# Product with B for five of sixteen pairs on GpSimd, rotation ended on GpSimd, first stack turned between the last projections

## The diff under test

In the scan, GpSimd makes the product with B for pairs 1, 4, 7, 10 and 13 of every sixteen (40 of the 128 steps) where it made pairs 3 and 7 of every eight (32 steps). It issues each three steps ahead, where it was four (two for the last pair of a sequence).

In the attention, VectorE makes only the two products with cos and sin; the two operations that combine them go to GpSimd, with two sets of buffers that share memory with the later probabilities. The first group's stack is turned in three pieces: after the projection of tile 6, between the two halves of tile 7, and after tile 7. VectorE copies the pieces out after the rotations of tiles 6, 6 and 7. The fourth piece of weight preparation goes between two of these copies, and the fifth behind the first group's maxima. TensorE waits for the last tile's bank only when group 2 is about to have its maxima taken.

```diff
--- before.py
+++ after.py
@@ -104,10 +104,10 @@
 PER = NS // 2
 NQ = NK * PER
 BQ_ = DC * PER
-POOL_P = (3, 7)
-BY_POOL = [q for q in range(NQ) if q % PER in POOL_P]
-RANK = [sum(p % PER not in POOL_P for p in range(q)) for q in range(NQ + 1)]
-AHEAD = {q - (2 if q % BQ_ == PER - 1 else 4): q for q in BY_POOL}
+POOL_Q = (1, 4, 7, 10, 13)
+BY_POOL = [q for q in range(NQ) if q % (2 * PER) in POOL_Q]
+RANK = [sum(p not in BY_POOL for p in range(q)) for q in range(NQ + 1)]
+AHEAD = {max(q - 3, -1): q for q in BY_POOL}
 LAG = 2
 GATE_U = (9, 10, 11, 13)
 WO_GROUPS = [(0, (0, 1, 2, 3)), (0, (4, 5, 6, 7)), (1, (0, 1, 2, 3)), (1, (4, 5))]
@@ -232,8 +232,8 @@
         BQ = at(o, 768); o += 768
         R = at(o, NT * QK).rearrange("p (i n) -> p i n", i=NT); o += NT * QK
         V1 = at(o, NT * KV * 32).rearrange("p (i k d) -> p i k d", i=NT, k=KV); o += NT * KV * 32
-        QC = at(o, QK).rearrange("p (h d) -> p h d", d=HD); o += QK
-        QS = at(o, QK).rearrange("p (h d) -> p h d", d=HD); o += QK
+        assert o == R0 + 11008
+        o += 2 * BANK
         SKW = TS_ * 5 * KROWS
         SK = at16(o, 2 * SKW).rearrange("p (k t s q d) -> p k t s q d", k=2, t=TS_, s=5, d=HD)
         SKF = at16(o, 2 * SKW).rearrange("p (k t s c) -> p k t s c", k=2, t=TS_, s=5); o += SKW
@@ -241,6 +241,7 @@
         LO = at16(o, TS_ * GC).rearrange("p (t s d) -> p t s d", t=TS_, d=HD); o += TS_ * GC // 2
         QT = at16(o, 4 * 5 * S).rearrange("p (k s t) -> p k s t", k=4, s=5); o += 4 * 5 * S // 2
         PR = at(o, 3 * REP * S).rearrange("p (k j t) -> p k j t", k=3, j=REP); o += 3 * REP * S
+        QCS = at(o - 3 * REP * S, 4 * QK).rearrange("p (k x h d) -> p k x h d", k=2, x=2, d=HD)
         OS = at(o, 2 * S).rearrange("p (k t) -> p k t", k=2); o += 2 * S
         MX = at(o, 32).rearrange("p (k t j) -> p k t j", k=2, t=TS_); o += 32
         MS = at16(o, 64).rearrange("p (k t m j) -> p k t m j", k=2, t=TS_, m=2)
@@ -573,15 +574,10 @@
                 t = i % TS_
                 cos, sin = (const(n)[:, t * HD:t * HD + HD].unsqueeze(1).broadcast_to([P, QK // HD, HD])
                             for n in ("cos", "sin"))
-                if i:
-                    dve.wait_ge(rope_done, i)
-                own.step(V.tensor_tensor(QC, ps, cos, ALU.mult))
-                V.tensor_tensor(QS, ps, sin, ALU.mult).then_inc(rope_read, 1)
-                dve.wait_ge(rope_read, i + 1)
-                r = R[:, i, :].rearrange("p (h d) -> p h d", d=HD)
-                V.tensor_tensor(r[:, :, 0:HD // 2], QC[:, :, 0:HD // 2], QS[:, :, HD // 2:HD], ALU.subtract)
-                V.tensor_tensor(r[:, :, HD // 2:HD], QS[:, :, 0:HD // 2], QC[:, :, HD // 2:HD], ALU.add)\
-                 .then_inc(rope_done, 1)
+                if i >= 2:
+                    dve.wait_ge(rope_done, i - 1)
+                own.step(V.tensor_tensor(QCS[:, i % 2, 0], ps, cos, ALU.mult))
+                V.tensor_tensor(QCS[:, i % 2, 1], ps, sin, ALU.mult).then_inc(rope_read, 1)
 
             def w3_prepare(part):
 
@@ -649,6 +645,15 @@
                     V.tensor_tensor(v, v, AM[:, 0, 3, w * (E // BLK):(w + 1) * (E // BLK)].unsqueeze(2)
                                     .broadcast_to([P, E // BLK, BLK]), ALU.mult).then_inc(nf_v, 1)
 
+            def evac_stack(g, r):
+
+                n = 3 * g + r
+                dve.wait_ge(sk_tr, n + 1)
+                w = 2 if r < 2 else 1
+                V.tensor_copy(QT[0:KROWS, g % 4, 2 * r:2 * r + w, :],
+                              bank(7)[0:KROWS].bitcast(BF16)[:, 0:w * S].rearrange("p (s t) -> p s t", s=w))\
+                 .then_inc(qt_ev, 1)
+
             for i in range(NT):
                 rope(i)
                 if i < 2:
@@ -656,8 +661,12 @@
                 if i == 1:
                     prepare(0)
                     first_tile()
-                if i >= 3:
+                if i == NT - 2:
+                    evac_stack(0, 0)
+                if 3 <= i < NT - 1:
                     w3_prepare(i - 3)
+                if i >= NT - 2:
+                    evac_stack(0, i - NT + 3)
 
             def row_max(g, t, j):
 
@@ -666,15 +675,6 @@
                 n = (g * TS_ + t) * REP + j
                 dve.wait_ge(max_ps, n + 1)
                 V.tensor_reduce(MX[:, g % 2, t, j:j + 1], bank(n % 2), AXX, ALU.max, negate=True).then_inc(max_read, 1)
-
-            def evac_stack(g, r):
-
-                n = 3 * g + r
-                dve.wait_ge(sk_tr, n + 1)
-                w = 2 if r < 2 else 1
-                V.tensor_copy(QT[0:KROWS, g % 4, 2 * r:2 * r + w, :],
-                              bank(7)[0:KROWS].bitcast(BF16)[:, 0:w * S].rearrange("p (s t) -> p s t", s=w))\
-                 .then_inc(qt_ev, 1)
 
             def finish(g):
 
@@ -692,7 +692,9 @@
                 xs = X[:, TS_ * b:TS_ * b + TS_, REP * HD * kv:REP * HD * kv + REP * HD]
                 V.tensor_tensor(xs, xs, TMP.rearrange("p t j d -> p t (j d)"), ALU.add).then_inc(x_attn, 1)
 
-            for n in range(-3, NG + 2):
+            for n in range(-2, NG + 2):
+                if n == -1:
+                    w3_prepare(4)
                 for t in range(TS_):
                     for j in range(REP):
                         if 0 <= n + 2 < NG:
@@ -862,7 +864,7 @@
 
             def times_b(q):
 
-                if q % PER in POOL_P:
+                if q in BY_POOL:
                     return
                 k, p, r = q // PER, q % PER, RANK[q]
                 if k % DC == 0:
@@ -1061,11 +1063,26 @@
                 G_.tensor_tensor(MS[:, g % 2, :, 1, :], MX[:, g % 2], MS[:, g % 2, :, 0, :], ALU.subtract)\
                   .then_inc(ms_ready, 1)
 
+            def rotate(i):
+
+                pool.wait_ge(rope_read, i + 1)
+                qc, qs = QCS[:, i % 2, 0], QCS[:, i % 2, 1]
+                r = R[:, i, :].rearrange("p (h d) -> p h d", d=HD)
+                G_.tensor_tensor(r[:, :, 0:HD // 2], qc[:, :, 0:HD // 2], qs[:, :, HD // 2:HD], ALU.subtract)
+                G_.tensor_tensor(r[:, :, HD // 2:HD], qs[:, :, 0:HD // 2], qc[:, :, HD // 2:HD], ALU.add).then_inc(rope_done, 1)
+
+            for i in range(TS_):
+                rotate(i)
             for part in range(4):
                 stack(0, part)
+            rotate(TS_)
+            for part in range(4):
+                stack(1, part)
+            for i in range(TS_ + 1, NT):
+                rotate(i)
             for n in range(-3, NG + 1):
                 for t in range(TS_):
-                    if n + 4 < NG:
+                    if 2 <= n + 4 < NG:
                         stack(n + 4, t)
                     sums(early(SLOT(n, t)), early(SLOT(n, t) + 1))
                 if 0 <= n + 2 < NG:
@@ -1407,6 +1424,25 @@
                         mm = T.transpose(bank(6 + i % 2)[:, c * P:c * P + P], XN[:, i % 2, c * P:c * P + P], ident)
                     mm.then_inc(ln_tr, 1)
 
+            used = {"mt": 0, "qt": 0, "et": 0}
+
+            def bank7_free():
+
+                for s_, n_ in ((mt_ev, used["mt"]), (qt_ev, used["qt"]), (et_used, used["et"])):
+                    if n_:
+                        pe.wait_ge(s_, n_)
+
+            def turn_stack(g, r):
+                pe.wait_ge(sk_ready, g + 1)
+                bank7_free()
+                used["qt"] += 1
+                dst = bank(7)[0:KROWS].bitcast(BF16)
+                for s in range(2 * r, min(2 * r + 2, 5)):
+                    for t in range(TS_):
+                        c = ((s - 2 * r) * TS_ + t) * P
+                        mm = T.transpose(dst[:, c:c + P], SKF[:, g % 2, t, s, :], identb)
+                mm.then_inc(sk_tr, 1)
+
             pe.wait_ge(ld_const, 16)
             transpose_ln(0, range(TS_))
             pe.wait_ge(ld_qkv, 32)
@@ -1419,28 +1455,16 @@
                     o_ = psum[:, (i % 2) * 2 * BANK + a:(i % 2) * 2 * BANK + a + n]
                     for c in range(EC):
                         mm = T.matmul(o_, XNT[:, c, i * P:i * P + P], WQ[:, c, a:a + n], start=(c == 0), stop=(c == EC - 1))
+                    if i == NT - 1 and a == 0:
+                        turn_stack(0, 1)
                 mm.then_inc(qkv_done, 1)
+                if i == NT - 2:
+                    pe.wait_ge(init_done, 4)
+                    pe.wait_ge(ln_ev, NT)
+                if i >= NT - 2:
+                    turn_stack(0, 2 * (i - NT + 2))
                 if i < TS_:
                     transpose_ln(0, (TS_ + i,))
-
-            used = {"mt": 0, "qt": 0, "et": 0}
-
-            def bank7_free():
-
-                for s_, n_ in ((mt_ev, used["mt"]), (qt_ev, used["qt"]), (et_used, used["et"])):
-                    if n_:
-                        pe.wait_ge(s_, n_)
-
-            def turn_stack(g, r):
-                pe.wait_ge(sk_ready, g + 1)
-                bank7_free()
-                used["qt"] += 1
-                dst = bank(7)[0:KROWS].bitcast(BF16)
-                for s in range(2 * r, min(2 * r + 2, 5)):
-                    for t in range(TS_):
```

(32 more changed lines are left out.)

## The computation

```python
# attention: 32 heads of 16, 8 key heads
q = _rope(xq, cos, sin); k = _rope(xk, cos, sin)      # t1*cos - t2*sin, t1*sin + t2*cos
scores = einsum(q, k) / sqrt(16); probs = softmax(scores); out = einsum(probs, v)
...
# scan over 512 tokens: 1024 channels x 16 states, for each of two sequences
dA = exp(d_t[..., None] * A)
state = dA * state + (d_t * u_t)[..., None] * B_t[:, None, :]
y_t = einsum('bdn,bn->bd', state, C_t)
```

## Baseline

| | before |
|---|---|
| time, median of 3 | 1318.93 us |
| profiled execution, its own time | 1320.02 us |
| its span in the trace | 1318.1 us |
| TensorE (matmul) busy | 1143.0 us, 87% |
| VectorE busy | 1119.0 us, 85% |
| ScalarE busy | 789.3 us, 60% |
| GpSimd busy | 568.2 us, 43% |
| TensorE granted clock, 20 to 62 us | 1.00 |
| the same, 75 to 90 us | 0.50 |

### Profiler output for the unedited kernel

How to read it: one execution, slowest core, us unless ns; L and a number is a source line. 1 busy time by engine, 2 the same in 40 slices (tenths; PEclk the granted TensorE clock), 3 DMA queues, 4 the chain that set the end, 5 groups by cost and what they waited for, 6 DMA issues and landing times. The chain is left out here.

```text
span 1318.1 us, 12081 instructions
## 1 busy us (share of the span) xinstructions
PE 1143.0 (87%) x3696; PEld 486.1 (37%) x3696; DVE 1119.0 (85%) x1290; ACT 789.3 (60%) x981; POOL 568.2 (43%) x448
## 2 busy tenths in 40 slices
PE   6868888888758799998889897889988999998998
PEld 4423333332234344443334332333333333344443
DVE  6877888888899999999867798999999998997311
ACT  1057888888698878898512567656665565543100
POOL 0266566662000000000000078998898999893000
PEclk9958999999889889998899999999999999999999
DMA  7000000000000000011000600100171011011000
GB/s 278 1 1 1 2 2 2 1 2 2 17 16 17 32 16 13 0 49 30 1 18 0 229 36 9 42 8 8 33 247 40 8 58 62 8 32 45 8 24 32
DMA packets 30989, 47.22 MB, mean 36 GB/s; under 512 B 8368, under 2 KB 16816, under 8 KB 30672
## 3 DMA queue, kind: packets, MB, share of 16 engines
q1 hardware_dynamic: 30928, 46.47, 10.4%
HBM read 44.10 MB, written 2.23 MB: 35 GB/s over the span
## 5 line engine op out<-in xcount | busy, mean ns | idle before, releaser
L1111 POOL TENSOR_TENSOR arena<-arena 128x1024 f32<-128x1024 f32 x128 | 300.3, 2360 | 44.1 <-DVE arena L888 43.3
L888 DVE TENSOR_TENSOR_SCAN arena<-psum,arena 128x1024 f32<-128x1024 f32 x128 | 290.0, 2276 | 2.5 <-POOL arena L1098 2.5
L1656 PE MATMUL psum<-arena 128*128 128x512 f32 x512 | 253.6, 610 | 16.5 <-POOL arena L1111 15.9
L1339 ACT ACTIVATE psum<-arena 128x512 f32<-128x512 f32 (+1 forms) x256 | 166.3, 682 | 155.0 <-DVE arena L888 154.2
L1205 ACT ACTIVATE arena<-arena 128x1024 f32<-128x1024 f32 (+2 forms) x210 | 223.1, 1106 | 46.3 <-DVE arena L732 37.1
L732 DVE SCALAR_TENSOR_TENSOR arena<-arena 128x1024 f32<-128x1024 f32 (+2 forms) x182 | 206.9, 1188 | 0.0
L668 DVE TENSOR_REDUCE arena<-psum 128x1 f32<-128x512 f32 x256 | 169.6, 685 | 40.2 <-PE psum L1451 37.9
L1004 POOL TENSOR_TENSOR arena<-arena 128x4 f32<-128x4 f32 x8 | 8.7, 1086 | 388.2 <-DVE arena L541 388.2
L1566 PE MATMUL psum<-arena 128*128 128x512 f32 (+1 forms) x352 | 164.2, 627 | 12.3 <-ACT arena L1240 12.2
L1656 PEld LDWEIGHTS psum<-arena 128*128 128x128 f32 x512 | 95.6, 194 | 158.4 <-issue 107.2
L1150 ACT ACTIVATE arena<-psum 128x1024 f32<-128x1024 f32 x128 | 126.1, 1021 | 40.7 <-PE psum L1469 40.6
(11 more groups left out here) (155 smaller groups left out, 1479.6 us busy)
## 6 DMA issues: line engine op xcount, KB each, us to landing
arena<-rows SPq DMA_DIRECT2D x32, 512.0 KB, 7.1
arena<-w SPq DMA_DIRECT2D x20, 256.0 KB, 3.0
arena<-w_in SPq DMA_DIRECT2D x16, 256.0 KB, 2.7
arena<-w_out SPq DMA_DIRECT2D x4, 1024.0 KB, 5.4
arena<-w SPq DMA_DIRECT2D x1, 2752.0 KB, 18.1
arena<-x SPq DMA_DIRECT2D x2, 1024.0 KB, 8.9
arena<-arena SPq DMA_DIRECT2D x128, 1.0 KB, 1.7
arena<-w_in SPq DMA_DIRECT2D x1, 2048.0 KB, 8.2
```

Source lines behind the costliest of these rows:

```text
L888: V.tensor_tensor_scan(HF_[:, q % HN, :], bank(2 + 2 * (q % 2), 2), db.rearrange("p n t -> p (n t)"), 0.0, ALU.mult, ALU.add).then_inc(sca ...
L1111: G_.tensor_tensor(G[q % GN], HF_[:, q % HN, :], CR[:, 2 * p:2 * p + 2, :].rearrange("p n t -> p (n t)"), ALU.mult)\
L1339: A.activation(psum[:, at_ + h:at_ + S], D[k % 2][:, h:S], ACT.Exp, scale=AC[:, NS * (k % DC) + n:NS * (k % DC) + n + 1]).then_inc(da_done, 1)
L1656: mm = T.matmul(bank(YS), ident, G[q % GN][:, h * S:h * S + S], start=False, stop=(p == PER - 1 and h == 1))
```

## Expected

VectorE was taken to set the pace at the attention's start and in the scan, with GpSimd becoming about as full in the scan. 1318.9 - 4.6 (start) - 3.5 (scan) gave about 1311 us, range 1304 to 1318 us.

## Measured

The kernel needs nearly the same time, 0.37% more.

The changed kernel takes 1324.53 us (median of 8 runs, 1322.34 to 1330.89) against 1319.5 us for the kernel before (8 runs, 1318.77 to 1325.48): the ratio is 1.0037, 95% interval 1.0024 to 1.0051. It is slower by about 5 us, where 1311 us was forecast. The profiled execution took 1330.89 us (span 1328.9 us), the longest of the eight, so its trace overstates the loss somewhat.

What follows compares the result with a forecast made beforehand.

Steps and rivals of the forecast that it cites:

- The new start of the attention: Start of the attention: first score rows 7.6 us earlier, 3.0 us given back by the moved weight piece, net about 4.6 us.
- The step that failed: Scan: 9.7 us less work on VectorE, 18.9 us more on GpSimd over 128 steps; about 3.5 us gained.
- a third of the 9.7 us: Scan: share of VectorE's saved work counted as gain, about 3.5 us, as VectorE and GpSimd wait for each other.
- The forecast's way to the slower side: Scan: GpSimd becomes the limit, late products cost 8 us in all, start gives only 4.6 us: 1322 us; slower 0.09.

## Review

### Why the prediction was wrong

The main cause of the slowdown is the place of the products that VectorE gave up in the scan, those of pairs 1 and 10 of every sixteen above all. In the kernel before, VectorE makes two products with B and two scans between the scan of a chunk's last pair and the multiplication by the gate, which needs TensorE's sum of that pair. Over the 15 gates within the scan stage it came to the gate 9.1 us after that scan began, and the sum was there after 8.7 us. The change gives the products of pairs 1 and 10 to GpSimd, one of the two ahead of each gate (1.2 us), so VectorE comes after 8.2 us; but the sum comes later, after 9.6 us. VectorE now waits at all 15 gates, 21.7 us against 3.5 us before. That is more than the 10.9 us of work that left it there.

What VectorE's early arrival does is shown by a run of its own: with GpSimd's old products and the new start, but the gate one product earlier, the kernel took 1322.42 us, not 1316.41 (4.1 us of that in the scan stage), and waited 11.1 us at the gates, with the sum as early as before (8.6 us). That is 7.6 of the 18.2 us by which the change raised the gate waits. The rest goes with the later sums, which the traces show and no run tried alone: at the seven gates behind pair 15 GpSimd now makes its product with B for pair 1 ahead of its product with C for pair 15, which begins 3.5 us after the scan on the mean, against 2.4 us before, and the sum there comes 1.5 us later (0.3 us behind pair 7); TensorE's clock fell in places, and ahead of one gate TensorE waited 1.6 us for a transfer of a weight. With the gate one product later and everything else as changed, the median was 1314.81 us, not 1324.53.

Point by point:

- The new start of the attention was forecast to bring 4.6 us: score rows 7.6 us earlier, less 3.0 us for a weight piece that moves behind them. It brought 4.0 us at the end of the attention, and 4.1 us in a kernel with the start alone (1316.41 against 1320.54 us, 0.3 to 4.5 us by the interval). The mechanism was right. The size came out nearly right by some luck: the rows came 8.3 us earlier and the weight piece took 4.27 us, and the two errors largely cancel.
- The step that failed is the scan's. VectorE was to lose 9.7 us of work, and the forecast said: "I count a third of the 9.7 us, about 3.5 us." (A third would be 3.2 us; why a third was not worked out.) The scan part cost about 9 us instead (5.0 us lost in the whole, 4.1 us gained by the start). The forecast added up the work of VectorE and GpSimd and let the two wait for one another. It did not ask which of VectorE's instructions would now be reached earlier, and whether what they need comes earlier too. The gate's input comes from TensorE, behind GpSimd's product with C, and came 0.9 us later on the mean.
- The forecast's way to the slower side, 1322 us, came near the time by luck, for its place was wrong: GpSimd was to become the limit, and its late products were to hold up the scans. No scan waited for a product with B after the change (2.5 us before), and GpSimd still waited 38.7 us for scans in the stage. What GpSimd's order did hold up was its product with C, and through TensorE's sum the gate. With only four products of sixteen on GpSimd but pairs 1 and 10 among them, the kernel took 1344.74 us, with 31.1 us at the gates: the place costs, at a load no larger than before.
- Whether a fifth product in sixteen is worth a few us is not shown. With the gate one product later, and TensorE's clock at 0.99 over the scan, the stage took 426.0 us against 429.2 us before. That was one trace; other runs of that kernel took up to 1331 us, and its median of 1314.81 us is not clear of the 1316.41 us with four products at the old places.
- TensorE's clock makes part of it. In the trace of the changed kernel it fell to 0.50 in four places of the scan up to 996 us (0.96 on the mean from 760 to 1190 us, 0.98 before). But from 1000 to 1200 us it was 1.00, and seven gates there waited 11.1 us, against 2.6 us at seven gates of the kernel before. The 48 steps from the 73rd scan to the 121st took 168.0 us with the clock at 1.00 throughout, against 163.4 us before at 0.99, and 166.4 us in the old scan with the gate earlier, at 1.00. (The kernel with the later gate took 166.5 us there in its fastest trace, at 0.98, so what that trace gained lies in the steps ahead.) So 4.6 us of the 10.5 us by which the traced stage grew were lost at full clock; the wait at the gate does not need the clock's fall, a fall makes it longer. In the 72 steps ahead of them, where 5.7 us were lost and the clock was 0.93 against 0.97, its share was not separated.

### What to carry to other kernels

When work is taken off an engine that runs in order, everything behind it in its queue is reached earlier; look, instruction by instruction, at what the next few need from other engines, and how long before they start it is there. On the engine that takes the work, look at what now stands behind it and who waits for that. Move work from places behind which nothing waits, or move the dependent instruction back by as much as was taken out ahead of it. Where three engines are each about 90% busy or more (TensorE 91%, VectorE 97% and GpSimd 89% over the scan before), the sum of busy times says little about what a change brings, and the list of waits by line says it at once.

### What the hardware showed that was not expected

**TensorE's clock spreads a kernel's time.** Ten runs of the kernel with the later gate lay between 1312.65 and 1331.21 us, and in three traces of it the granted clock over the scan was 0.99, 0.97 and 0.93, with times of 1312.84, 1319.98 and 1331.12 us. In one place TensorE idled 2.22 us for GpSimd, and the clock then stood at 0.50, which is 1.2 GHz, until 876 us; the wait at the next gate was 3.75 us, against 0.89 us in the fastest trace, where the clock stayed at 1.00. The Trainium skill's page "TensorE: Matmul & The Clock Gate", section "What's actually happening", says that the chip grants the clock by how busy the engine has lately been. This trace agrees in that the fall came behind a pause; but in the fastest trace the clock held 1.00 behind the same pause of 2.21 us, and in the kernel before behind one of 2.63 us (at 1003.7 us). What decides between the two cases no run here shows. GpSimd waited longer for the scans the lower the clock was: 25.6, 31.8 and 36.1 us in the three traces.

**VectorE and GpSimd slowed one another in the start, and not in the scan.** VectorE's weight piece at 80.95 us took 4.27 us instead of 3.02. It began while GpSimd was in this product, 1.4 us before its end:

```profile
80.01 2.33 POOL L1023 TENSOR_TENSOR arena<-arena 128x1024 f32<-128x1024 f32 x1
```

GpSimd's next three small copies, begun beside the weight piece, took 3.38 us and ended 0.45 us after it (in the kernel before, three such copies took 0.59 us). One of GpSimd's rotation operations took 4.17 us, the usual one 0.88, beside the other weight piece, which kept its 3.01 us. In the first overlap the weight piece lost about what was left of GpSimd's product, and the copies ended just behind the weight piece; in the second GpSimd alone lost time. The Trainium skill's page "GPSIMD Engine Reference", section "Specifications", says that GpSimd shares its interfaces to SBUF with VectorE and that they contend when a VectorE instruction has two inputs from SBUF; the weight piece has two such inputs, and the trace agrees. The scans and products with B on VectorE read one of their two inputs from PSUM, and GpSimd's products took 2.35 us beside them after the change, 2.36 us before.
